# Four score chunks copied and shifted by ScalarE, and a loop body of one batch, in an attention block

**Profiler page.** One profiled execution on the slowest core, in us unless ns is written; L12 is line 12 of the kernel. 1 busy time (PEld: TensorE's weight loads), 2 busy tenths in 40 slices (PEclk: granted clock), 3 DMA queues, 4 the chain that ended last, 5 costly groups with the idle time before them and its releaser, 6 DMA issues. The chain is left out here.

```text
span 3185.4 us, 49683 instructions
## 1 busy us (share of the span) xinstructions
PE 2997.8 (94%) x11698; PEld 1822.5 (57%) x11698; DVE 2752.7 (86%) x5565; ACT 1776.9 (56%) x3734; POOL 686.2 (22%) x1160
## 2 busy tenths in 40 slices
PE   4599999999999999999999999999999999599998
PEld 3356656555666665656565656655565655355554
DVE  5499999999999999999999999999999999266666
ACT  2366656666666666666666666666666665233332
POOL 0022212222222122212222222222212222133333
PEclk7799999999999999999999999999999999799999
DMA  3422222222222222222222222222222220245442
GB/s 126 127 71 65 65 65 65 65 65 65 65 65 65 65 65 65 65 65 65 65 59 57 61 64 65 65 65 65 65 65 65 65 47 8 52 103 110 104 110 61
DMA packets 187267, 221.70 MB, mean 70 GB/s; under 512 B 21144, under 2 KB 123680, under 8 KB 182432
## 3 DMA queue, kind: packets, MB, share of 16 engines
q1 hardware_dynamic: 185504, 215.49, 26.9%
q0 software_dynamic: 1536, 4.20, 0.3%
HBM read 93.25 MB, written 25.69 MB: 37 GB/s over the span
## 5 line engine op out<-in xcount | busy, mean ns | idle before, releaser
L364 PE MATMUL n_pO<-n_pr,n_va 128*65 128x512 f32 x2048 | 1056.5, 597 | 47.4 <-ACT n_pr L434 23.4
L434 ACT ACTIVATE n_pr<-n_pT 128x512 f32<-128x512 f32 x1024 | 597.5, 596 | 453.0 <-PE n_pT L350 298.3
L346 PE MATMUL n_pT<-n_qs,n_ks 128*128 128x512 f32 x1536 | 777.1, 587 | 0.0
L449 POOL TENSOR_TENSOR n_wX<-n_T,n_C 128x184 f32<-128x184 f32 x512 | 282.0, 551 | 1857.8 <-DVE n_T L487 1444.2
L327 PE MATMUL n_pS<-n_ks,n_qs 128*128 128x512 f32 x2048 | 595.1, 413 | 28.0 <-DVE n_fmax L480 18.3
L346 PEld LDWEIGHTS n_pT<-n_qs,n_ks 128*128 128x128 f32 x1536 | 288.8, 190 | 391.3 <-issue 379.0
L504 DVE COPY_PREDICATED n_X<-n_low_bits,n_X 128x720 f32<-128x720 uint8 (+2 forms) x384 | 411.7, 1072 | 18.7
L327 PEld LDWEIGHTS n_pS<-n_ks,n_qs 128*128 128x128 f32 x2048 | 363.8, 190 | 111.4 <-issue 51.2
L364 PEld LDWEIGHTS n_pO<-n_pr,n_va 128*65 128x65 f32 x2048 | 260.4, 136 | 279.5 <-issue 118.5
L504 DVE COPY_PREDICATED n_X<-n_high_bits,n_X 128x608 f32<-128x608 uint8 (+2 forms) x384 | 367.8, 958 | 4.4 <-DVE n_low_bits L494 3.0
L477 DVE TENSOR_REDUCE n_fmax<-n_pS 128x1 f32<-128x512 f32 x512 | 348.0, 680 | 20.2 <-PE n_pS L327 19.9
(11 more groups left out here) (135 smaller groups left out, 3805.0 us busy)
## 6 DMA issues: line engine op xcount, KB each, us to landing
n_hTb<-hT_scratch SPq DMA_DIRECT2D x32, 1024.0 KB, 4.9
n_ks<-n_hi SPq DMA_DIRECT2D x256, 128.0 KB, 2.4
n_ks<-n_lo SPq DMA_DIRECT2D x256, 128.0 KB, 2.4
n_qs<-n_hi SPq DMA_DIRECT2D x128, 128.0 KB, 2.3
n_qs<-n_lo SPq DMA_DIRECT2D x128, 128.0 KB, 2.4
attnT_scratch<-n_oraw SPq DMA_DIRECT2D x128, 128.0 KB
aT<-attnT_scratch SPq DMA_DIRECT2D x32, 512.0 KB, 4.6
rc<-recip_scratch SPq DMA_DIRECT2D x64, 256.0 KB, 8.5
```

The costliest lines, as they stand in the source:

```text
L346: pe.matmul(bank[:, 0:IW], ks[:, c * 128:(c + 1) * 128], m.qs[pp][h][:, part * IW:(part + 1) * IW], start=(j == 0), stop=False)
L364: pe.matmul(m.pO[0:DH + 1, 0:IW], m.va[pp][:, c, h, :], m.pr[c % RING][:, 0:IW], start=(c == 0), stop=(c == CHUNKS - 1)).then_inc(pv_done, 1)
L434: act.activation(m.pr[c % RING][:, 0:IW], m.pT[c % 2][:, 0:IW], ACT.Exp).then_inc(exp_done, 1)
L449: gp.tensor_tensor(wX[:, t, 0:W], T[:, t, :], C[:, t, 0:W], ALU.subtract).then_inc(w_made, 1)
```

**Starting point.**

| | before |
|---|---|
| median of 3 runs | 3188.52 us (3185.62 to 3190.48) |
| the profiled execution | 3187.12 us, span 3185.4 us |
| TensorE busy | 2997.8 us (94%) |
| VectorE busy | 2752.7 us (86%) |
| ScalarE busy | 1776.9 us (56%) |
| GpSimd busy | 686.2 us (22%) |

**Computes.**

```python
sim = jnp.einsum('bid,bjd->bij', q, k) * scale
G = jax.nn.sigmoid(sim)
P = jnp.flip(jnp.cumsum(jnp.flip(G, axis=-1), axis=-1), axis=-1)
P = jnp.minimum(P, T_MAX - 1)
...
w = P - P_floor
sim = sim + w * E_ceil + (1.0 - w) * E_floor    # E = q @ pos_emb, taken at ceil and floor of P
attn = jax.nn.softmax(sim, axis=-1)
out = jnp.einsum('bij,bjd->bid', attn, v)
```

**Change tried.** The copy of the scores to SBUF takes the last 512 keys of a row, not 256, so there are four near and four far chunks. The near chunks come first in the order of the eight. ScalarE subtracts the maximum from the copied scores by a bias per query, in four passes per unit, so near chunks are plain transposes with no product for the row; far chunks still have that product. The maxima are kept negated. The loop body is one batch, 8 pairs or 32 units, with first and last turns still written out; the tokens are loaded once per batch into one buffer. The buffers of the output and of the row maximum become single.

```diff
-    NB, W, ZW, WP = 4, WINDOW, 256, WINDOW + 1
+    NB, W, ZW, WP = 4, WINDOW, 512, WINDOW + 1
...
-    UB = 2 * UP
+    PB = 8
+    UB = PB * UP
...
-    nbody = PAIRS // 2
+    nbody = PAIRS // PB
...
+    key_chunk = [(c + CHUNKS - NCH) % CHUNKS for c in range(CHUNKS)]
...
+    def load_tokens(sp, bi):
+
+        ge(sp, proj_mm, PJ * PB * bi)
+        apart(sp, spare)
+        sp.dma_start(m.hTb[:, :, :], hT_d[bass.ds(bi, 1)].rearrange("a p k n -> p (a k) n")).then_inc(tokens, 16)
...
         ge(pe, exp_done, g * CHUNKS + c - 1)
-        if c < FCH:
+        if c < NCH:
+            if c == 0:
+                pe.wait_ge(z_shifted, g + 1)
+            for t in range(NB):
+                last = pe.transpose(bank[:, t * 128:(t + 1) * 128], zs[s % 4][:, t, c * 128:(c + 1) * 128], ident[:, :])
+        else:
             for j, ks in enumerate(m.ks[pp][h]):
-                pe.matmul(bank[:, 0:IW], ks[:, c * 128:(c + 1) * 128], m.qs[pp][h][:, part * IW:(part + 1) * IW],
-                          start=(j == 0), stop=False)
-            if c == 0:
+                pe.matmul(bank[:, 0:IW], ks[:, (c - NCH) * 128:(c - NCH + 1) * 128],
+                          m.qs[pp][h][:, part * IW:(part + 1) * IW], start=(j == 0), stop=False)
+            if c == NCH:
                 pe.wait_ge(row_set, g + 1)
             last = pe.matmul(bank[:, 0:IW], m.onesR[:, :], m.rb[:, :], start=False, stop=True)
-        else:
-
-            pe.matmul(bank[:, 0:IW], m.onesR[:, :], m.rb[:, :], start=True, stop=False)
-            for t in range(NB):
-                last = pe.matmul(bank[:, t * 128:(t + 1) * 128], zs[s % 4][:, t, (c - FCH) * 128:(c - FCH + 1) * 128],
-                                 ident[:, :], is_transpose=True, start=False, stop=(t == NB - 1))
...
+    def act_shift(act, g, s, tiles):
+
+        act.wait_ge(row_top, g + 1)
+        for t in tiles:
+            last = act.activation(zs[s % 4][:, t, :], zs[s % 4][:, t, :], ACT.Identity, bias=m.shift[:, t:t + 1])
+        if NB - 1 in tiles:
+            last.then_inc(z_shifted, 1)
...
     def dve_row_top(dve, g, s):
 
-        nf = m.nf[s % 2]
         dve.wait_ge(logits_summed, g + 1)
         dve.wait_ge(far_top, g + 1)
-        ge(dve, row_mm, g - 1)
-        dve.tensor_tensor(nf[:, :, 0], m.top[:, :], m.zmax[:, :], ALU.max).then_inc(nf_hi, 1)
-        dve.tensor_tensor(m.top[:, :], m.top[:, :], m.zmax[:, :], ALU.max).then_inc(row_top, 1)
+        ge(dve, z_shifted, g)
+        ge(dve, row_mm, g)
+        dve.scalar_tensor_tensor(m.shift[:, :], m.zmax[:, :], -1.0, m.top[:, :], ALU.mult, ALU.min).then_inc(row_top, 1)
+        dve.scalar_tensor_tensor(m.nf[:, :, 0], m.zmax[:, :], -1.0, m.top[:, :], ALU.mult, ALU.min).then_inc(nf_hi, 1)
+
+    def dve_row_low(dve, g):
+
+        dve.wait_ge(row_top, g + 1)
         dve.wait_ge(nf_hi, g + 1)
-        dve.wait_ge(row_top, g + 1)
-        dve.tensor_tensor(nf[:, :, 32], m.top[:, :], nf[:, :, 0].bitcast(FP32), ALU.subtract).then_inc(nf_ready, 1)
+        dve.tensor_tensor(m.nf[:, :, 32], m.shift[:, :], m.nf[:, :, 0].bitcast(FP32), ALU.subtract).then_inc(nf_ready, 1)
...
             exp(5)
+            if after:
+                act_shift(act, *after, (0, 1))
             exp(6)
+            if after:
+                act_shift(act, *after, (2, 3))
             scores(2)
...
                 dve_covered(dve, mid[0])
+            if before:
+                dve_row_low(dve, before[0])
+            if mid:
                 dve_far_top(dve, *mid)
...
+            if s == (PB - 1) * UP and not (isinstance(it, int) and it == nbody - 1):
+                load_tokens(sp, it + 1)
```

More of the change, by code:

```diff
@@ L216, in near_attention @@
     UP = 2 * UH
-    UB = 2 * UP
+    PB = 8
+    UB = PB * UP
     FAR = N - W
-    FCH = (N - ZW) // 128
+    NCH = ZW // 128
     EX = ZW - W
     G = PAIRS * UP
-    nbody = PAIRS // 2
+    nbody = PAIRS // PB
     sem = lambda n: m.sem(f"near_{n}")
@@ L230, in near_attention @@
     far_top, row_top, nf_hi, nf_ready = sem("far_top"), sem("row_top"), sem("nf_hi"), sem("nf_ready")
+    z_shifted = sem("z_shifted")
     row_mm, row_set = sem("row_mm"), sem("row_set")
     logits_ready, exp_done, pv_done, O_copied = sem("logits_ready"), sem("exp_done"), sem("pv_done"), sem("O_copied")
-    stored = [sem("stored_even"), sem("stored_odd")]
-    loaded = [sem("loaded_even"), sem("loaded_odd")]
+    stored = sem("stored")
+    loaded, tokens = [sem("loaded_even"), sem("loaded_odd")], sem("tokens")
     proj_mm, proj_set, lo_set = sem("proj_mm"), sem("proj_set"), sem("lo_set")
@@ L242, in near_attention @@
     LOWS = {0: 0, 1: 1, 4: 2, 5: 3}
-    LD = 4 * 16
+    LD = 3 * 16
+    assert PB == H // 2
     HALVES = [slice(0, 2 * WP), slice(2 * WP, 4 * WP)]
@@ L264, in load_pair @@
         apart(sp, spare)
-        bi, p = n // (H // 2), n % (H // 2)
-        sp.dma_start(m.hTb[pp][:, :, :], hT_d[bass.ds(bi, 1)].rearrange("a p k n -> p (a k) n")).then_inc(loaded[pp], 16)
+        p = n % (H // 2)
         for which, (src, off) in enumerate(((Wq, 0), (Wkv, 0), (Wkv, H * DH))):
@@ L292, in bank_free, with pe_project @@
         ge(pe, proj_set, uses)
-    def pe_project(pe, n, pp, i, rows, turn):
-        x, w = m.hTb[pp], m.wd[pp]
+    def pe_project(pe, n, pp, i, rows, turn, batch):
+        x, w = m.hTb, m.wd[pp]
         bank_free(pe, rows, PJ * n + i)
@@ L298, in pe_project @@
             pe.wait_ge(loaded[pp], LD * turn)
+            pe.wait_ge(tokens, 16 * batch + 16)
         what, half = USES[i]
@@ L336, in pe_row @@
         for t in range(NB):
-            last = pe.matmul(m.pM[:, t * 128:(t + 1) * 128], m.nf[s % 2][:, t, :], m.identR[:, :], start=True, stop=True)
+            last = pe.matmul(m.pM[:, t * 128:(t + 1) * 128], m.nf[:, t, :], m.identR[:, :], start=True, stop=True)
         last.then_inc(row_mm, 1)
@@ L363, in pe_values @@
         pe.wait_ge(exp_done, g * CHUNKS + c + 1)
-        pe.matmul(m.pO[0:DH + 1, 0:IW], m.va[pp][:, c, h, :], m.pr[c % RING][:, 0:IW], start=(c == 0),
+        pe.matmul(m.pO[0:DH + 1, 0:IW], m.va[pp][:, key_chunk[c], h, :], m.pr[c % RING][:, 0:IW], start=(c == 0),
                   stop=(c == CHUNKS - 1)).then_inc(pv_done, 1)
@@ L371, in act_scores @@
             ge(act, C_ready, 2 * (g - 1))
-            ge(act, logits_ready, (g - 3) * CHUNKS)
+            ge(act, logits_ready, (g - 4) * CHUNKS + NCH)
         act.wait_ge(S_ready, g * NB + t + 1)
@@ L437, in act_out @@
         act.wait_ge(pv_done, (g + 1) * CHUNKS)
-        ge(act, stored[s % 2], 32 * (g // 2))
-        act.activation(m.oraw[s % 2][:, 0:IW], m.pO[0:DH + 1, 0:IW], ACT.Copy).then_inc(O_copied, 1)
+        ge(act, stored, 32 * g)
+        act.activation(m.oraw[:, 0:IW], m.pO[0:DH + 1, 0:IW], ACT.Copy).then_inc(O_copied, 1)
     def pool_fractions(gp, g, t):
@@ L476, in dve_top @@
             dve.wait_ge(S_ready, g * NB + t + 1)
-            dve.reduce_max(m.fmax[s % 2][:, t:t + 1], sl[:, 0:512], AX)
+            dve.reduce_max(m.fmax[s % 2][:, t:t + 1], sl[:, 0:512], AX, negate=True)
         if 1 in halves:
             dve.wait_ge(S_read, g * NB + t + 1)
-            dve.reduce_max(m.fmax[s % 2][:, NB + t:NB + t + 1], sl[:, 512:FAR], AX).then_inc(S_max, 1)
+            dve.reduce_max(m.fmax[s % 2][:, NB + t:NB + t + 1], sl[:, 512:FAR], AX, negate=True).then_inc(S_max, 1)
     def dve_guard(dve, g):
@@ L516, in dve_far_top @@
         ge(dve, nf_ready, g)
-        dve.tensor_tensor(m.top[:, :], fmax[:, 0:NB], fmax[:, NB:2 * NB], ALU.max).then_inc(far_top, 1)
+        dve.tensor_tensor(m.top[:, :], fmax[:, 0:NB], fmax[:, NB:2 * NB], ALU.min).then_inc(far_top, 1)
     def dve_products(dve, g):
@@ L561, in sp_store @@
         sp.dma_start(attnT_d[bass.ds(n, 1), h, :, part * IW:(part + 1) * IW].rearrange("a d n -> (a d) n"),
-                     m.oraw[s % 2][0:DH, 0:IW]).then_inc(stored[s % 2], 16)
+                     m.oraw[0:DH, 0:IW]).then_inc(stored, 16)
         sp.dma_start(sums_d[bass.ds(n, 1), h, part * IW:(part + 1) * IW],
-                     m.oraw[s % 2][DH:DH + 1, 0:IW]).then_inc(stored[s % 2], 16)
+                     m.oraw[DH:DH + 1, 0:IW]).then_inc(stored, 16)
     def run(eng, slot):
@@ L587, in project_at @@
         target = half + (0 if off == 0 else 1)
-        if off not in SHARE or (isinstance(it, int) and 2 * it + target >= PAIRS):
+        if off not in SHARE or (isinstance(it, int) and PB * it + target >= PAIRS):
             return None
-        return 2 * it + target, target % 2, SHARE[off]
+        return PB * it + target, target % 2, SHARE[off]
     PROJECT_AT = (0, 2, 6)
@@ L601, in uses_before @@
                 ahead += len(uses) if off < s % UP else sum(1 for k in range(len(uses)) if PROJECT_AT[k] < c)
-        total = PJ * (2 * it + s // UP) + 6 + ahead
+        total = PJ * (PB * it + s // UP) + 6 + ahead
         if isinstance(it, int):
@@ L609, in _, with turn_of @@
         for i in range(6):
-            pe_project(pe, 0, 0, i, 0, 1)
+            pe_project(pe, 0, 0, i, 0, 1, 0)
```

(33 more changed lines are left out.)

**Estimate beforehand.** The prediction took VectorE as much the bound as TensorE, about 20.4 us per unit. Gains of 30, 13 and 8 us on VectorE's path, together about 50 us, gave 3138 us, range 3095 to 3180.

**Outcome.** Run time went up by 1.2%.

The kernel got slower. The time went from 3187.27 us (median of 4 runs, 3185.62 to 3190.48) to 3225.75 us (median of 4, 3222.42 to 3227.85): a ratio of 1.0119, with a 95% interval of 1.0101 to 1.0136.

The account below looks back on a forecast made before the run.

Parts of the forecast that it names:

- TensorE's relief: On TensorE, fewer score and row products against eight added transposes: 2 us less per unit, mostly ending as TensorE waiting.
- the loop's turn: On VectorE's path, loop turns fall from fourteen to two: 12 x 2.5 us = 30 us gained.
- the wait inside the row maximum, 13 us: On VectorE, a wait of 5.1 us per 49 units gets filled with other work: 13 us over 128 units.
- half of the waits for scores and gates, 8 us: On VectorE, perhaps half of 6.2 us of waits per 1000 us for TensorE and ScalarE goes: 8 us.
- 3.4 us more on 12.7 busy per unit, which fits in 20 us: On ScalarE, four added passes under 0.82 us each and a longer copy fit in its idle time.
- The counter-case: Passes precede exponentials TensorE needs; scores reach VectorE later, losing 0.6 us per unit beyond loop's gain: about 3230 us; chance 0.14.

**Why the prediction was wrong.**

The prediction said 3138 us, faster; the kernel took 3225.75 us against 3187.27, 1.2% slower.

**The main cause.** The four passes by which ScalarE subtracts the maximum, 0.74 us each, stand in its program order ahead of its copy of the third tile's scores, and VectorE, which sets the pace, has to wait for that copy: 92.2 us over the run, where that wait was zero. Without the passes the changed kernel took 3159.32 us, so they cost 66 us; four passes of that size over a constant, put into the kernel before with nothing else changed, cost 65 us (3253.02 against 3188.27).

**Right: TensorE's relief buys next to nothing.** The prediction read from the waits that VectorE is as much the bound as TensorE, which is 98% busy by its records, and that most of TensorE's relief would end as TensorE waiting. With two chunks less to compute, four row products less (the prediction counted two), and without the passes, the kernel took 3159.32 us, as long within the noise as the kernel before with the longer loop body alone, 3163.39 us, though TensorE's busy time in the kernel with the whole change fell by 106 us. So, without the price of the passes, the change gained 29 us of the 50 that were forecast, and the loop's turns account for nearly all of it.

**Right in kind, a little small in size: the loop's turn.** The term was 30 us for twelve turns. The kernel before with the longer body alone took 24.9 us less, and thirteen waits of VectorE that nothing in the profile explained, 32.7 us together, shrank to one of 2.5 us. The Trainium skill, "Runtime: NRT & Kernel Launch", section "Instruction fetch mechanics", says that a taken branch to code that is not in the window held on the chip stalls until it is fetched. This case's trace agrees as far as it goes: waits of up to 2.7 us that come with the turns and go with them; no run shows a fetch at a turn.

**Wrong: the wait inside the row maximum, 13 us.** The prediction counted this wait as filled with other work. The operation that gives the low part of the maximum was indeed set apart from its input, and its own wait fell from 13.4 to 4.9 us over the run. But the next small operation on VectorE, the far maximum, took it over: its idle time rose from 6.4 us, 5.2 of them from loop turns, to 13.2 us. With the longer loop body alone, where the turns are gone and the order is the old one, that idle time was 0.8 us. The net is no gain.

**Not found: half of the waits for scores and gates, 8 us.** In 1000 us of the loop VectorE waited 2.4 us for TensorE's scores and 3.8 for ScalarE's gates before; in the changed kernel without the passes it was 2.9 and 2.0 us. That is some 3 us over the run, not 8.

**Wrong, and the step that failed: "3.4 us more on 12.7 busy per unit, which fits in 20 us".** The prediction let ScalarE's four passes and the longer copy cost nothing, since they fit in its idle time. The work was even sized a little high: ScalarE's busy time rose from 1776.9 to 2116.6 us, 2.7 us per unit. But whether it fits was judged against the period of a unit. What mattered was the slack at the place: in the unit looked at, ScalarE's third copy ended 2.1 us before VectorE came for it, while the two pairs of passes take 2.4 us from start to start and the three longer copies up to then 0.24 us more each. The excess comes to about 1 us, an estimate from one unit; the wait was 39.1 us in the 48 units of 1000 us, 0.8 us each. That it is an excess over a slack, and not a price per pass, is shown by leaving out two of the four passes: the time fell to 3163.16 us, with 10.9 us of that wait over the whole run, so two passes are almost free and the other two cost over 60 us.

**The counter-case came near, by another path.** At a chance of 0.14 for slower, the prediction named the passes' place in ScalarE's order: they stand before exponentials that TensorE waits for, so scores reach VectorE later, at 0.6 us per unit and 3230 us. The place and the size were right: 66 us are 0.5 us per unit. The path was not: VectorE's wait for TensorE's scores at the first part of the maximum fell, from 19.9 to 14.5 us over the run, and what came late was ScalarE's own copy. The 3230 us come out only if the 0.6 us are meant before the loop's gain (77 us less 30 is 3235 us); as a loss beyond that gain, as it is worded, it would be about 3265 us. So that the number lies so near is in part luck. The question was settled by rows that were at hand, the times at which the copy ended and the maximum began.

**What the wait gave back.** The 94 us of idle time before the maximum cost only 66. Part of the difference is that VectorE's busy time fell by 13.0 us. The place is the predicated copy of 704 elements (groups by shape, whole run, before and then after):

```profile
L504 DVE COPY_PREDICATED n_X<-n_high_bits,n_X 128x704 f32<-128x704 uint8 x128 | 142.7, 1115 | 0.1
```

```profile
L522 DVE COPY_PREDICATED n_X<-n_high_bits,n_X 128x704 f32<-128x704 uint8 x128 | 122.3, 955 | 0.1
```

It follows the maximum that now comes late, and took 1115 ns before and 955 ns after, 20 us over the run. In the units looked at, a GpSimd product was running when it began in the kernel before and none in the kernel after. The Trainium skill, "SBUF — State Buffer", section "SBUF: two separate sides", says that a VectorE operation with two SBUF inputs and a GpSimd operation that reads SBUF shut each other out of one shared pair of ports. The trace agrees in direction, by 160 ns. So do the other runs: the copy took 1112 to 1117 ns wherever the maximum just before it hardly waited, 1059 with two of the four passes and 996 with the passes put into the kernel before. No run took the GpSimd product away, so this remains a reading of the traces.

**What stays open.** With the third copy alone moved ahead of the passes the kernel took 3214.90 us, and 51.3 us of the wait were left, now for the fourth copy; 41 us less of this wait gave only 11 us, since VectorE was busy for longer and waited more for ScalarE's table and TensorE's scores. With all four passes behind all copies and the gates, the wait for copies fell to 9.6 us, but the kernel took 3622.89 us: TensorE's transposes waited 391 us for the passes. How much of those 397 us over the changed kernel is the wait, and how much the lower clock that TensorE had meanwhile, wasn't parted. Nor was a place tried that meets both deadlines, nor the maximum without its wait for the copy, whose result it doesn't use.

**What to carry to other kernels.**

Before work is put into an engine that has time to spare, look for the operation behind it in the same engine's program order that another engine waits for, and read from the timeline how long before its use it ends: that slack, not the engine's idle share, is what the new work may take. Here work within it was almost free (two of the four passes, 4 us), and what went over it was paid in most rounds (over 60 us). When the busiest engine is relieved, ask first whether the next one ever waits for it; here VectorE hardly waited for TensorE, and the relief bought nothing that could be measured.

**What the runs showed of the hardware.**

Each turn of the loop, whose body is written out, cost about 2.1 us of time (24.9 us for twelve). A body four times as long, 32 units, added no wait of its own to VectorE's idle time: at its one turn VectorE waited 2.5 us, and at those of the short body 2.4 to 2.7 us.

A ScalarE pass over 128x512 from SBUF to SBUF took 0.74 us here, more than the 0.62 us of the copy of the same size from the score bank. The pass also adds a value per row, so that the place of its input is the reason is not shown.

With the passes behind all copies, TensorE stood still for about 3 us in each unit, and its mean granted clock in the middle of the loop was 0.92 of the full one, between its two levels of 1.2 and 2.4 GHz, where it was 1.00 before and after the change (stretch of 1000 us: busy times by engine, then clock and DMA):

```profile
1000.00:2000.00 1000.00, 865.51 (x3368) 518.34 (x3367) 808.78 (x1518) 666.25 (x1303) 177.33 (x336) 0.92 0.19 46
```
